# The last four key tiles turned by transposing DMA transfers, with a new order of work

## The diff under test

Key tiles 0 to 3 are turned as before. Tiles 4 to 7 are turned by `dma_start_transpose` from `pad` to `kst`, issued by the sync engine, which waits for all parts of the group. Their semaphores replace `takeK` in the waits of `m` and `s2`. The eight transfers of own rows stand behind these four in the sync engine's program. One lot of five idle matmuls is gone. The whole order is new; the extract shows the stretches with the turned keys.

```diff
-IDLE = [(30, None, 0), (8, None, 0), (5, "agg_done", 1), (5, "agg_done", 2)]
+IDLE = [(30, None, 0), (8, None, 0), (5, "agg_done", 1)]
+TURNED = 4
-        "takeK": "aaaaaaaa",
+        "takeK": "aaaa",
...
-takekq.3 v.3@2 rms.15 more.2 takeV.3 most.0 lo.2 rms.16 qT2.0@3 most.1 takeQ2.0 seed.3 m.5@6 keyT.4@2 qT2.1@3 qT.2@5 mr.4 takeQ2.1 rms.17 takeK.4 s2.0@3
-idle.3@0 most.2 rms.18 takeQ.2 keyT.5@2 rms.19 kn.3 m.6@0 e2.0 mr.5 takeK.5 s2.1@6 s2.2@2 v2.0@5 hi.3 mr.6 most.3 r1.3 e2.1 e2.2 m.7@0 moreh.3 s2.3@6 v2.1
-mid.3 qT2.2@2 mr.7 e2.3 lo.3 v2.2 more.3 takeQ2.2 v2.3 sums.0 qT2.3@2 m.8@6 qT.3@0 takeQ2.3 keyT.6@5 takeQ.3 m.9@0 mr.8 keyT.7@7 takeK.6 m.10@4 s2.4@2 most.4
-mr.9 takeK.7 e2.4 m.11@6 mr.10 s2.5@0 mr.11 e2.5 m.12@4 back.0@2 mr.12 s2.6@0 e2.6 v2.4@3 qT2.4@6 m.13@0 mr.13 inverse.0 s2.7@4 e2.7 takeQ2.4 v2.5 m.14@4
...
+takeQ2.0 more.2 m.4@4 v.2@3 takeV.1 rms.16 seed.3 takeV.2 keyT.4 mr.4 m.5@6 rms.17 qT.2@0 most.1 v.3@1 rms.18 most.2 takeQ.2 rms.19 qT2.1@4 takeQ2.1 s2.0@4
+m.6@2 mr.5 takeV.3 mr.6 kn.3 e2.0 s2.1@0 hi.3 r1.3 m.7@6 e2.1 v2.0@5 most.3 mid.3 s2.2@2 qT2.2@0 lo.3 e2.2 takeQ2.2 moreh.3 keyT.5 v2.1 more.3 s2.3@3 keyT.6
+qT2.3@0 takeQ2.3 e2.3 v2.2 m.8@0 mr.7 mr.8 s2.4@2 qT.3@6 takeQ.3 v2.3 m.9@6 sums.0 keyT.7 s2.5@4 mr.9 e2.4 m.10@0 e2.5 back.0@2 v2.4@3 m.11@6 lower.0 mr.10
...
+        keys_in = {t: sem(f"keys_in{t}") for t in range(TURNED, NT)}
...
+            for what, n in ORDER:
+                if what == "keyT" and n >= TURNED:
+                    g, i = divmod(n, 2)
+                    wait_sides(sp, "lo", g)
+                    sp.wait_ge(more_ready, g + 1)
+                    wait_sides(sp, "moreh", g)
+                    sp.dma_start_transpose(kst[:, :, n * P:(n + 1) * P], pad[:, g, AT[i]:AT[i] + H * SLOT]).then_inc(keys_in[n], 16)
             for t in range(NT):
                 i = t % SHARE
                 sp.wait_ge(x1_ready, t + 1)
...
+            def keys_ready(t1):
+                wait_sides(pe, "takeK", min(t1, TURNED) - 1)
+                for t in range(TURNED, t1):
+                    pe.wait_ge(keys_in[t], 16)
...
-                elif what == "keyT":
+                elif what == "keyT" and n < TURNED:
...
-                    wait_sides(pe, "takeK", (k0 + keys) // P - 1)
+                    keys_ready((k0 + keys) // P)
...
-                    wait_sides(pe, "takeK", kb)
+                    keys_ready(kb + 1)
```

More of the change, by code:

```diff
@@ L156 @@
 xn.2 takeX.0 xn.3 ln.4 q.0@2 ln.5 ln.6 xT.1@5 ln.7 takeq.0 agg.2 takefold.1 root.2 scores.0@2 takeX.1 scores.1@6 top.0 choose.0 q.1@1 top.1 negm.0 vo.0@3
-takeq.1 choose.1 cm.0 negm.1 exp.0 xn.4 exp.1 xn.5 xn.6 scores.2@5 takevo.0 xn.7 xT.2@1 scores.3@0 takeX.2 select.0 top.2 select.1 negm.2 choose.2 turn.0@3
-bias.0 turn.1@4 top.3 q.2@1 choose.3 negm.3 takeT.0 av.0@6 lower.0 takeT.1 exp.2 takeq.2 av.1@2 exp.3 rden.0 scores.4@4 select.2 rden.1 nqk.0 x1.0 scores.5@6
-x1.1 select.3 turn.2@0 stats.0 top.4 stats.1 choose.4 top.5 turn.3@3 wc.0@2 takeT.2 negm.4 av.2@0 choose.5 takeT.3 bias.1 negm.5 exp.4 exp.5 rden.2 av.3@3
@@ L160 @@
[L160 to L163, removed]
@@ L164 @@
-takekq.2 x1.6 keyT.1@3 rden.7 takeK.0 stats.6 rms.10 rms.11 x1.7 takeQ.0 takeK.1 keyT.2@4 seed.2 takeK.2 keyT.3@0 takeK.3 stats.7 m.0@1 qT.1@5 z.3 rms.12
-zT.3@7 rms.13 rms.14 kn.2 takeQ.1 mr.0 m.1@5 v.1@3 hi.2 mr.1 v.2@2 m.2@0 m.3@5 r1.2 takez.3 kq.3@7 mr.2 zroot.3 takeV.1 moreh.2 mid.2 mr.3 takeV.2 m.4@0
-takekq.3 v.3@2 rms.15 more.2 takeV.3 most.0 lo.2 rms.16 qT2.0@3 most.1 takeQ2.0 seed.3 m.5@6 keyT.4@2 qT2.1@3 qT.2@5 mr.4 takeQ2.1 rms.17 takeK.4 s2.0@3
-idle.3@0 most.2 rms.18 takeQ.2 keyT.5@2 rms.19 kn.3 m.6@0 e2.0 mr.5 takeK.5 s2.1@6 s2.2@2 v2.0@5 hi.3 mr.6 most.3 r1.3 e2.1 e2.2 m.7@0 moreh.3 s2.3@6 v2.1
@@ L168 @@
-mid.3 qT2.2@2 mr.7 e2.3 lo.3 v2.2 more.3 takeQ2.2 v2.3 sums.0 qT2.3@2 m.8@6 qT.3@0 takeQ2.3 keyT.6@5 takeQ.3 m.9@0 mr.8 keyT.7@7 takeK.6 m.10@4 s2.4@2 most.4
-mr.9 takeK.7 e2.4 m.11@6 mr.10 s2.5@0 mr.11 e2.5 m.12@4 back.0@2 mr.12 s2.6@0 e2.6 v2.4@3 qT2.4@6 m.13@0 mr.13 inverse.0 s2.7@4 e2.7 takeQ2.4 v2.5 m.14@4
-most.5 qT2.5@6 v2.6 mr.14 takeQ2.5 v2.7 s2.8@6 m.15@0 sums.1 e2.8 s2.9@4 back.1@3 m.16@6 heads.0 e2.9 mr.15 v2.8@2 s2.10@0 mr.16 m.17@4 e2.10 most.6 v2.9
-mr.17 qT2.6@6 s2.11@0 y.0 takeQ2.6 s2.12@6 y.1 e2.11 m.18@4 v2.10 mr.18 v2.11 inverse.1 heads.1 e2.12 m.19@0 s2.13@4 mr.19 root.3 s2.14@6 aoT.0@3 e2.13 v2.12
@@ L172 @@
[L172 to L179, removed]
@@ L180 @@
-weights.16 weights.17 out.3 down.7@6 out.4 out.5 out.6 out.7
+takeq.1 choose.1 cm.0 negm.1 exp.0 xn.4 exp.1 xn.5 xn.6 xn.7 scores.2@7 select.0 top.2 xT.2@5 takeX.2 takevo.0 negm.2 select.1 scores.3@1 choose.2 turn.0@0
+turn.1@6 takeT.0 takeT.1 top.3 q.2@2 bias.0 av.0@6 exp.2 av.1@4 choose.3 takeq.2 rden.0 negm.3 select.2 rden.1 exp.3 scores.4@2 turn.2@1 x1.0 takeT.2
+scores.5@5 x1.1 select.3 top.4 stats.0 turn.3@7 av.2@0 choose.4 takeT.3 negm.4 nqk.0 zT.0@4 exp.4 bias.1 av.3@1 top.5 stats.1 choose.5 rden.2 negm.5 select.4
@@ new lines @@
+wc.0@2 rden.3 takez.0 scores.6@3 exp.5 takewc.0 x1.2 turn.4@6 x1.3 select.5 z.0 scores.7@0 stats.2 kq.0@5 zroot.0 top.6 negm.6 stats.3 choose.6 takeT.4 z.1
+exp.6 zT.1@7 top.7 vo.1@6 v.0@2 turn.5@3 takez.1 takekq.0 zroot.1 negm.7 choose.7 takevo.1 kq.1@7 rms.0 exp.7 av.4@5 select.6 rms.1 takeT.5 seed.0 select.7
+rms.2 rms.3 rms.4 takekq.1 turn.6@0 rms.5 rden.4 av.5@4 turn.7@6 takeT.6 rms.6 seed.1 kn.0 takeT.7 hi.0 rms.7 rden.5 rms.8 rms.9 x1.4 kn.1 moreh.0 x1.5 av.6@0
+stats.4 stats.5 r1.0 hi.1 z.2 zroot.2 rden.6 zT.2@7 x1.6 r1.1 mid.0 stats.6 takez.2 av.7@6 lo.0 mid.1 more.0 moreh.1 rden.7 kq.2@1 takeV.0 takekq.2 x1.7
@@ new lines @@
+keyT.0@4 takeK.0 keyT.1@5 more.1 rms.10 takeK.1 rms.11 qT.0@7 takeQ.0 lo.1 keyT.2@4 stats.7 seed.2 keyT.3@5 takeK.2 m.0@2 rms.12 takeK.3 z.3 qT.1@7 rms.13
+rms.14 takeQ.1 m.1@0 kn.2 mr.0 zT.3@4 mr.1 hi.2 r1.2 m.2@2 moreh.2 zroot.3 v.1@6 takez.3 mr.2 m.3@0 mid.2 kq.3@7 most.0 takekq.3 qT2.0@2 mr.3 lo.2 rms.15
+takeQ2.0 more.2 m.4@4 v.2@3 takeV.1 rms.16 seed.3 takeV.2 keyT.4 mr.4 m.5@6 rms.17 qT.2@0 most.1 v.3@1 rms.18 most.2 takeQ.2 rms.19 qT2.1@4 takeQ2.1 s2.0@4
+m.6@2 mr.5 takeV.3 mr.6 kn.3 e2.0 s2.1@0 hi.3 r1.3 m.7@6 e2.1 v2.0@5 most.3 mid.3 s2.2@2 qT2.2@0 lo.3 e2.2 takeQ2.2 moreh.3 keyT.5 v2.1 more.3 s2.3@3 keyT.6
@@ new lines @@
+qT2.3@0 takeQ2.3 e2.3 v2.2 m.8@0 mr.7 mr.8 s2.4@2 qT.3@6 takeQ.3 v2.3 m.9@6 sums.0 keyT.7 s2.5@4 mr.9 e2.4 m.10@0 e2.5 back.0@2 v2.4@3 m.11@6 lower.0 mr.10
+s2.6@0 e2.6 most.4 m.12@4 inverse.0 mr.11 s2.7@0 qT2.4@6 e2.7 v2.5 mr.12 most.5 m.13@0 mr.13 takeQ2.4 v2.6 m.14@4 qT2.5@6 mr.14 v2.7 takeQ2.5 s2.8@6 m.15@0
+s2.9@4 e2.8 m.16@6 heads.0 mr.15 e2.9 v2.8@2 mr.16 s2.10@0 v2.9 m.17@4 most.6 e2.10 qT2.6@6 takeQ2.6 sums.1 mr.17 s2.11@0 back.1@3 y.0 inverse.1 e2.11 s2.12@6
+e2.12 y.1 m.18@4 root.3 m.19@0 v2.10 v2.11 mr.18 s2.13@4 heads.1 mr.19 s2.14@6 aoT.0@3 v2.12 e2.13 e2.14 takeA.0 s2.15@4 e2.15 s2.16@0 v2.13 e2.16 s2.17@5
@@ new lines @@
+s2.18@3 e2.17 v2.14 e2.18 v2.15 v2.16@0 proj.0@5 most.7 s2.19@6 sums.2 y.2 x2.0 s2.20@1 qT2.7@3 e2.19 takeQ2.7 e2.20 v2.17 x2.1 v2.18 s2.21@4 e2.21 root.4
+s2.22@6 e2.22 s2.23@2 v2.19 v2.20 e2.23 v2.21 x2.2 s2.24@4 base.0 e2.24 s2.25@6 e2.25 xfT.0@1 takeF.0 v2.22 v2.23 s2.26@1 s2.27@4 v2.24 v2.25 e2.26 e2.27
+s2.28@6 s2.29@2 e2.28 gate.0@1 v2.26 v2.27 e2.29 v2.28 logits.0 logits.1 v2.29 back.2@3 hb.0@5 logits.2 table.0 logits.3 sums.3 act.0 logits.4 back.3@4 hb.1@0
+inverse.2 win.0 heads.2 hb.2@6 inverse.3 gtanh.0 heads.3 win.1 act.1 aoT.1@3 takeA.1 act.2 win.2 hb.3@5 act.3 weights.0 proj.1@7 x2.3 x2.4 hb.4@4 act.4 silu.0
@@ new lines @@
+hb.5@6 root.5 hb.6@2 act.5 act.6 x2.5 xfT.1@0 hb.7@6 weights.1 glu.0 win.3 takeF.1 act.7 base.1 gate.1@1 win.4 weights.2 weights.3 logits.5 logits.6 hb.8@2
+weights.4 logits.7 hb.9@7 down.0@5 logits.8 act.8 weights.5 weights.6 logits.9 hb.10@2 weights.7 win.5 weights.8 act.9 silu.1 hb.11@3 out.0 win.6 gtanh.1
+act.10 weights.9 weights.10 act.11 win.7 win.8 hb.12@6 weights.11 act.12 win.9 weights.12 down.1@5 hb.13@7 out.1 weights.13 hb.14@0 act.13 act.14 down.2@3
+glu.1 weights.14 hb.15@6 down.3@4 weights.15 weights.16 act.15 weights.17 out.2 down.4@5 out.3 down.5@6 out.4 out.5 down.6@1 down.7@0 out.6 out.7
```

## The computation

```python
# first block
q, k, v = (ln(x) @ W + b for W, b in ...)
scores = q @ k.T / sqrt(128) + causal
attn = softmax(keep_top_8(scores)); x = x + (attn @ v) @ Wo + bo
# second block
xn = ln(x); h = rms(xn) * n1_w
q, k = rms(heads(h @ wq.T)) * qn_w, rms(heads(h @ wk.T)) * kn_w   # 16 heads of 8
v = heads(h @ wv.T)
ao = softmax(causal(q @ k.T / sqrt(8))) @ v @ wo.T    # first 32 columns set to 0
y = xn + ao; xf = rms(y) * n2_w
moe = sum of the top two of four experts of xf, by a softmax gate
x = x + y + moe
```

## Where the time went without the edit

| | |
|---|---|
| median of 3 runs | 97.13 us (97.01 to 97.7) |
| the profiled execution | 97.32 us, span 95.5 us (slowest core) |
| busy over the span | PE 89.6, DVE 79.0, ACT 62.7, POOL 32.2 us |
| 38 to 48 us | PE 9.01, DVE 9.57, ACT 8.60 us busy |
| 52 to 56 us | PE 3.83, DVE 3.96, ACT 2.67 us busy |
| 56 to 60 us | PE 3.62, DVE 4.00, ACT 2.92 us busy |
| 60 to 70 us | PE 9.87, DVE 9.86, ACT 6.50 us busy |
| 70 to 80 us | PE 9.89, DVE 5.46, ACT 9.44 us busy |
| four idle matmul lots | 48 matmuls, the last five from 49.4 to 49.9 us |
| own rows' transfers | issued from 16.3 to 40.6 us, about 507 ns each on the queue |
| first reader of the own rows | VectorE's statistics (L892) at 67.3 us |

### One profiled run, no edit

The page is one execution under the profiler, slowest core; times in us unless marked ns, Lnnn a source line. Parts: engine busy times, 40 slices in busy tenths (PEclk is TensorE's granted clock), DMA queues, the critical chain, the costliest instruction groups (busy, mean ns, idle before and its releaser), DMA issues.

```text
span 95.5 us, 3276 instructions; the slowest of 8 cores (94.6 to 95.5 us)
## 1 busy us (share of the span) xinstructions
PE 89.6 (94%) x1268; PEld 67.9 (71%) x1268; DVE 79.0 (83%) x260; ACT 62.7 (66%) x141; POOL 32.2 (34%) x102
## 2 busy tenths in 40 slices
PE   5998999999999999899889998999999999999990
PEld 5996745686599999767374664463467688999990
DVE  6366999999999996999999999999977239559761
ACT  1524377085499897969979667476878999575310
POOL 6570866332770058547934410101310200200000
PEclk9999999999999999999999999999999999999999
DMA  1979988000000000000000000000000000000000
GB/s 3 290 106 268 325 219 341 28 0 10 7 0 0 10 13 0 7 17 0 0 0 7 0 7 0 0 7 0 7 0 0 7 7 3 0 0 7 3 27 27
DMA packets 2384, 4.19 MB, mean 44 GB/s; under 512 B 320, under 2 KB 1856, under 8 KB 2368
## 3 DMA queue, kind: packets, MB, share of 16 engines
q1 hardware_dynamic: 1936, 3.64, 13.7%
q10 hardware_dynamic: 432, 0.34, 1.2%
HBM read 3.72 MB, written 0.13 MB: 40 GB/s over the span
## 4 chain that ended last, share of the span: by engine, by line
PE 38%; DVE 20%; issue 14%; POOL 10%; DMA 7%; ACT 6%; SPq 1%; DVEq 0%; ACTq 0%; POOLq 0%
PE ps L1258 9%; PE ps L1225 9%; DMA xs<-in_x 7%; DVE mx L880 6%; PE ps L1211 5%; PE ps L1268 4%; PE ps L1196 3%; DVE repl L810 3%; DVE m L804 3%; PE ps L1042 3%; POOL er L598 2%; POOL kq L466 2%; POOL zr L594 2%; DVE psel L817 2%; POOL kq L470 1%
## 5 line engine op out<-in xcount | busy, mean ns | idle before, releaser
L880 DVE TENSOR_REDUCE mx<-ps 128x2 f32<-128x1024 f32 (+1 forms) x20 | 23.8, 1215 | 0.1
L755 ACT ACTIVATE pt<-ps 128x512 f32<-128x512 f32 (+3 forms) x30 | 19.2, 689 | 4.2 <-PE ps L1215 2.4
L1225 PE MATMUL ps<-pt,vg 128*32 128x128 f32 (+3 forms) x240 | 11.3, 301 | 0.0
L1126 PE MATMUL ps<-xT,qT 128*128 128x512 f32 (+3 forms) x24 | 9.1, 498 | 0.5 <-ACT qT L683 0.5
L1141 PEld LDWEIGHTS ps<-vo,pselT 128*128 128x128 f32 x72 | 8.7, 191 | 0.7 <-issue 0.5
L1196 PE MATMUL ps<-kst,qst 64*64 64x512 bf16 (+1 forms) x96 | 8.5, 358 | 0.6 <-DVE mx L880 0.4
L1141 PE MATMUL ps<-vo,pselT 128*128 128x129 f32 x72 | 9.0, 275 | 0.0
L1211 PEld LDWEIGHTS ps<-qst,kst 64*128 64x128 bf16 x240 | 5.3, 94 | 4.8 <-DVE mx L880 1.5
L1211 PE MATMUL ps<-qst,kst 64*128 64x64 bf16 (+3 forms) x240 | 8.3, 197 | 0.4 <-ACT kst L503 0.2
L695 ACT ACTIVATE prob<-ps,negm 128x128 f32<-128x128 f32 (+7 forms) x8 | 5.9, 742 | 3.3 <-POOL negm L611 2.7
L702 ACT COPY pselT<-ps 128x128 f32<-128x128 f32 (+7 forms) x8 | 5.0, 640 | 4.0 <-PE ps L1134 4.0
(11 more groups left out here) (180 smaller groups left out, 212.5 us busy)
## 6 DMA issues: line engine op xcount, KB each, us to landing
w<-in_wts SPq DMA_DIRECT2D x1, 1024.0 KB, 11.4
w<-in_wts SPq DMA_DIRECT2D x1, 962.0 KB, 8.9
xq<-in_xp SPq DMA_DIRECT2D x1, 640.0 KB, 6.1
xs<-in_x SPq DMA_DIRECT2D x2, 128.0 KB, 3.4
xs<-in_x SPq DMA_DIRECT2D x1, 256.0 KB, 6.6
cst<-in_place SPq DMA_DIRECT2D x1, 160.0 KB, 8.9
w<-in_wqkvo ACTq DMA_DIRECT2D x1, 132.0 KB, 3.4
w<-in_wqkvo ACTq DMA_DIRECT2D x1, 128.0 KB, 3.7
```

The lines of the kernel that those rows point to most:

```text
L755: nc.scalar.activation(pt[:, n % NPT, :, :, 0:wdt], two("s2", n, 2 * CH).rearrange("p (a n q) -> p a n q", a=2, n=4)[:, :, :, 0:wdt], ACT. ...
L880: v.tensor_reduce(mx[:, g, p:p + pairs, part_].rearrange("p (i y) -> p y i", y=2), two("m", n, 2 * CH).rearrange("p (y i k) -> p y i k", y ...
L1126: last = mm(bank[:, 0:wdt], qT[:, n * P:(n + 1) * P], xT[:, k0:k0 + wdt], start=True, stop=not diag)
L1225: last = mm(bank[32 * i:32 * i + 32, :, at:at + half], vg[:, kb, 4 * quad + i, :], pt[:, n % NPT, :, i, 0:half], start=first, stop=final)
```

## Forecast, written ahead of the run

The prediction took TensorE, with no time left from 60 to 80 us, to bound the end: 97.1 - 2.9 (spared) + 1.0 (stall) + 0.5 (new order) = 95.7 us, range 94.0 to 99.6 us.

## On the chip

Run time went up by 1.3%.

The changed kernel took 98.48 us (98.11 to 98.67, 4 runs) beside 97.31 us (97.01 to 97.7, 4 runs) of the kernel before on the same chip: a ratio of 1.0126, with a 95% interval of 1.0098 to 1.0154. It became slower by 1.3%, where a gain of 1.4 us had been forecast.

The account below looks back on a forecast made before the run.

Parts of the forecast that it names:

- TensorE's spared time shortens the end: From 60 to 80 us TensorE has no time left, so up to 2.9 us spared earlier shortens the end.
- spared time is filled with score and value steps: TensorE time spared from 44 to 60 us can be filled with score and value steps otherwise done later.
- the 2.9 us: TensorE time on offer: 2.5 us of transposes for tiles 4 to 7 and about 0.45 us of idle matmuls.
- The order's price: The new order of the steps should give back some of the gain, entered as 0.5 us.
- The transfers: Four transfers of 256 KB: estimated 3 us for one transposing transfer, 4 to 5 us for two in a row.
- the stall behind them: Tiles 6 and 7 have only 4 us of slack before reduction m.11 near 58.4 us: about 1 us VectorE stall.
- The own rows: Eight issues of 0.51 us behind the transposing transfers end near 63 us, landing before their reader at 67.3 us.
- The way to a slower kernel that the prediction called the strongest: Transposing transfers take 5 us or more, one after the other; tile 7 lands 6 us late for m.11: about 100.5 us.

## Looking back

### Why the prediction was wrong

**That TensorE's spared time shortens the end: this step failed.** The prediction took 2.9 us off because TensorE was over nine tenths busy and had no time left from 60 to 80 us. Measured in the old order, the term is worth about 0.1 us. Until 71 us VectorE sets the pace: in the kernel before it has no listed wait from 42 to 71 us, and the change takes nothing from it. With key tiles 4 to 7 not turned at all, in the old order, the cores that kept their clock needed 28.97 to 29.07 us for the stretch of VectorE's maximum reductions instead of 29.13 us, and the same 22.43 us from there to the last matmul. The whole kernel took 98.5 us instead of 97.3 us, for reasons told below and in part open. With only ScalarE's copies of these tiles left out it took 97.4 us. TensorE's later work follows the last reduction wherever that falls: in the kernel before and in three runs of its order those 22.43 us stood on every core (22.42 to 22.44 us), while the reductions took 28.97 to 32.68 us. No run made VectorE's own work smaller, so that it is VectorE that binds is read from its missing waits and from these runs, and not shown by relieving it.

**That spared time is filled with score and value steps: it was not.** Up to 71 us both kernels have run the same 136 score and 112 value matmuls on core 5, and TensorE is busy for 28.9 instead of 31.0 us. The order puts the same steps behind the last reduction. Whether another order could pull some of them forward, and so make the 2.9 us good in part, was not tried.

**The main cause of the slower kernel is its new order, which was needed to hide the transfers' landing; waiting for the landing is the rest.** With the transfers in the old order the kernel took 101.4 us: TensorE waited 2.67 us for tile 7, and then its clock halved. The new order avoids that, at a price of its own: with no transfers in it and nobody waiting for any it still took 98.2 us, 1.0074 of the kernel before (1.0031 to 1.0117), out of the 1.0126 (1.0098 to 1.0154) of the whole change. The mean span of a core was 95.19 us before, 95.59 us with the new order alone and 95.91 us with the whole change, so that 0.40 of the 0.72 us are the order's. It loses them in two places. It spends 29.53 us in the reductions where the old order spends 29.13 us, with waits of VectorE of about 0.2 us each that were not there before. And on three or four of eight cores it has a hole of 0.33 to 0.63 us in TensorE's stream near 75 us, of which the slowest core of the changed kernel's profile had the longest of that kernel, 0.61 us. Which of the moved steps brings VectorE's waits stays open.

**The order's price: about right, but underived.** The prediction said that the new order should give back 0.5 us of the gain, without a row for it. Measured, the new order alone cost 0.7 us of the kernel's time by the ratio (1.0074), 0.9 us by the medians (98.19 beside 97.26 us), and 0.4 us of a core's mean span. With the 2.9 us at nothing, the prediction's other terms would have given 97.1 + 1.0 + 0.5 = 98.6 us, beside 98.5 us measured; that this is so close is in part luck, as the stall was put too high and the order too low.

**The transfers: rightly sized; the stall behind them: too large.** The estimate was 3 us for one and 4 to 5 us for two in a row. One landed 3.3 us after its issue began, of which it held the queue for 1.25 us, and the last two together went from 53.6 to 58.2 us. The stall was put at 1 us; with nobody waiting the stretch of reductions fell from 29.82 to 29.53 us, so it is 0.29 us. The DMA engines moved 189 GB/s on core 5 from 48 to 50 us with a busy share of 1.01. The Trainium skill gives 261 GB/s for transposing transfers with a non-contiguous middle dimension, measured on one kernel ("DMA: Bandwidth & Descriptors", section "Latency and other measured facts"); the rate measured here is the lower one.

**The own rows: right.** Their eight transfers stood behind the transposing ones and were issued from 56.3 to 62.4 us, and VectorE's statistics at 67.8 us, their first reader, had no wait for them.

**The way to a slower kernel that the prediction called the strongest was not the one that came.** It was that a transposing transfer takes 5 us or more. The kernel became slower with transfers as fast as estimated.

**What the prediction left out: the clock.** The change takes TensorE work out of a stretch where VectorE binds, so it makes TensorE idler. With these tiles not turned at all, in the old order, the granted clock over the span fell to 0.982 on 9 of 32 cores in four executions; with TensorE's transposes kept and only the copies out it was 0.996 or more on all 80 in ten. The Trainium skill says that the slow clock is the default and that activity lifts it ("TensorE: Matmul & The Clock Gate", section "What's actually happening"). The trace agrees in that the clock fell in the kernel whose TensorE did less, though not on every core of it. Such a core was longer by nearly 1 us, but in three of the four executions the slowest core was another one; in the one that was profiled its output store ended 1.8 us later than usual. The changed kernel itself kept 0.996 to 1.0, so the clock is no part of its loss.

### What to carry to other kernels

Before counting an engine's spared time as a gain, look for the engine without waits in that stretch: if it is another one, the spared time may be worth next to nothing there, as it was here, and the run that shows it is the one with the work left out altogether. Compare how many of the later steps were really pulled forward. Where TensorE's spare work also holds its clock, taking it out can cost time on the cores whose clock then falls (nearly 1 us here). Look at what the slowest core lost before giving its time to such a cause. And a reordering that hides a latency has to be priced by itself, with the latency left out.

### What the runs showed of the hardware

- TensorE's clock fell without a long pause. In the old order without any turning of tiles 4 to 7, on core 0, it was busy for 1.22 of the 2 us before 50 us, its longest wait was 0.94 us, and the granted clock then was 0.61 and 0.54 over the next 4 us (0.50 is the 1.2 GHz level). On core 2 of the same execution, busy for 1.06 of those 2 us, the clock stayed at 1.00. On core 3 it stayed at 1.00 there and was 0.53 from 58 to 60 us. What tells such cores apart stays open.
- Four transposing transfers of 256 KB took 4,224 packets (6,160 on their queue against 1,936 before) and kept the DMA engines busy at a share of 0.99 to 1.01 from 48 to 50 and from 54 to 56 us (core 5), yet with nobody waiting for them the stretch of reductions was the same with and without them, 29.53 us.
- TensorE's stream can have a hole where nothing is waited for. One of over 0.3 us came after about 970 matmuls and as many weight loads on 4 of 8 cores of the changed kernel, 3 of 8 and 4 of 8 in the two runs of its order without the waits and without the transfers (where two more cores each had one of 0.11 to 0.15 us at the same place), and on none once five more matmuls stood ahead of it. The Trainium skill says that an engine's instructions are fetched in blocks while it runs, at a cost that is mostly hidden ("Runtime: NRT & Kernel Launch", section "Instruction fetch mechanics"); no run here shows that this hole is such a fetch.
- The store of the output can end late by itself. In the run without any turning, on core 6, the span ended 4.12 us after the last matmul; on the other seven cores it was 2.3 to 2.5 us.
